# Two-layer graph network in fp32 on one core: another set-up of the first bias, of W0's low part and of graph 1's input

## The diff under test

The three rows of bk are no longer spread to 128 partitions by the DMA: they are loaded as three lines of 256 from ScalarE's queue, and one product with ones, in plain fp32, sums and spreads them into a PSUM bank, from where ScalarE copies the sum. W0's low part is made by VectorE in place of GpSimd. Graph 1's input is loaded in two halves with a semaphore each; ScalarE makes the high part of each half and GpSimd the low part. The products of graph 1's tiles 0 and 1 take both tiles in turn, the passes with the input's high part first, chunk by chunk, then those with its low part.

```diff
-        bk0_rows = x1_bv_flat[:, 0:3 * D]
+        bk0_lines = x1_bv_flat[0:3, 0:E]
+        ones = x1_bv_flat[0:3, T * D - P:T * D]
...
+        BK0_SPREAD = ps[5]
...
 # SyncE
-            load(bk0_rows, bk0.to_broadcast([P, 3 * D]), bk0_loaded)
             load(bv0_row, bv0.to_broadcast([P, D]), ab_loaded)
             load(ab_col, ab.to_broadcast([P, 1]), ab_loaded)
-            load_xt(1, 1)
+            second = x_t[1].rearrange("(p c) n -> p c n", c=C)
+            load(xt[:, 1, 0, :], second[:, 0, :], xt1_loaded)
+            load(xt[:, 1, 1, :], second[:, 1, :], xt_loaded[1])
...
 # TensorE, first_step
+                pe.wait_ge(bk0_loaded, 16)
+                pe.matmul(BK0_SPREAD[:, 0:E], ones, bk0_lines, start=True, stop=True).then_inc(bk0_spread, 1)
                 xw(at, range(T), ("w0s",))
...
 # TensorE, in xw: the bank is shared with tile 3
+                        elif at.is_step(-2) and t == 3 and n == 0:
+                            pe.wait_ge(bias_step, 1)
...
+            def second_xw(at):
+                wait(pe, y2_lo_ready, at.tile(1, 1))
+                for part, parts_ready in ((x1t_hi, xt_hi_ready), (x1t_lo, xt_lo_ready)):
+                    for c in range(C):
+                        wait(pe, parts_ready, at.chunk(2, c))
+                        for t in (0, 1):
+                            to12, to0s = xw_banks(at, t)
+                            first, last = part is x1t_hi and c == 0, part is x1t_lo and c == C - 1
+                            for w in (w_hi, w_lo) if part is x1t_hi else (w_hi,):
+                                start = first and w is w_hi
+                                last12 = pe.matmul(to12[:, :], part[:, c, nodes(t)], w[:, c, 0:2 * D], start=start, stop=last)
+                                last0s = pe.matmul(to0s[:, 0:E], part[:, c, nodes(t)], w[:, c, 2 * D:2 * D + E],
+                                                   start=start, stop=last)
...
             def ahead_step(at):
-                xw(at, (0, 1))
+                second_xw(at)
                 layer1_weights(at)
...
 # ScalarE, step -2: between tile 0 and tile 1 of the evictions, and before the leaky relu
+                    if at.is_step(-2):
+                        act.wait_ge(bk0_spread, 1)
+                        act.activation(u0_bias[:, :], BK0_SPREAD[:, 0:E], ACT.Copy).then_inc(bias_step, 1)
...
+                if at.is_step(-2):
+                    for c in range(C):
+                        act.wait_ge(xt_loaded[1] if c else xt1_loaded, 16)
+                        act.activation(x1t_hi[:, c, :], xt[:, 1, c, :], ACT.Copy).then_inc(xt_hi_ready, T // C)
...
 # ScalarE's loads, after W1, W2 and Wv
+            load(x1_bv_flat[0:3, 0:D], bk0.rearrange("o (k d) -> (o k) d", k=3), bk0_loaded)
...
 # VectorE, after the attention columns' low part
+            dve.wait_ge(w0_hi_made, 1)
+            w0 = slice(2 * D, 3 * D)
+            split_lo(w_lo[:, :, w0], w_raw[:, :, w0], w_hi[:, :, w0]).then_inc(w0_split, 1)
             dve.wait_ge(ab_loaded, 16 * 2)
...
 # GpSimd
+            pool.memset(ones, 1.0)
+            pool.memset(bk0_lines[:, D:E], 0.0)
...
-            pool.wait_ge(w0_hi_made, 1)
-            w0 = slice(2 * D, 3 * D)
-            pool.tensor_tensor(w_lo[:, :, w0], w_raw[:, :, w0], plain(w_hi[:, :, w0]), ALU.subtract).then_inc(w0_split, 1)
-            pool.memset(u0_bias[:, D:E], 0.0).then_inc(bias_step, 1)
-            pool.wait_ge(bk0_loaded, 16)
-            pool.tensor_tensor(u0_bias[:, 0:D], bk0_rows[:, 0:D], bk0_rows[:, D:2 * D], ALU.add).then_inc(bias_step, 1)
-            pool.wait_ge(bias_step, 2)
-            pool.tensor_tensor(u0_bias[:, 0:D], u0_bias[:, 0:D], bk0_rows[:, 2 * D:3 * D], ALU.add).then_inc(bias_step, 1)
...
 # GpSimd, xt_split
-                x_hi, x_lo = (x1t_hi, x1t_lo) if at.is_step(-1) else (xt_hi, xt_lo)
+                if at.is_step(-1):
+                    for c in range(C):
+                        wait(pool, xt_hi_ready, at.chunk(2, c))
+                        pool.tensor_tensor(x1t_lo[:, c, :], xt[:, 1, c, :], plain(x1t_hi[:, c, :]),
+                                           ALU.subtract).then_inc(xt_lo_ready, T // C)
+                    return
```

More of the change, by code:

```diff
@@ L147, in gnn_two_layer_kernel @@
         xt0_loaded, ab_loaded, bk0_loaded = sem("xt0_loaded"), sem("ab_loaded"), sem("bk0_loaded")
+        xt1_loaded, bk0_spread = sem("xt1_loaded"), sem("bk0_spread")
         wqk_loaded, w1_loaded = sem("wqk_loaded"), sem("w1_loaded")
@@ L531, in layer1_weights @@
                 last.then_inc(m_done, 1)
+            def second_xw(at):
[11 more added lines that the diff above has]
+                                                   start=start, stop=last)
+                            if last:
+                                last12.then_inc(w12_done, 1)
+                                last0s.then_inc(w0s_done, 1)
             def ahead_step(at):
-                xw(at, (0, 1))
+                second_xw(at)
                 layer1_weights(at)
@@ L752, in _ @@
             dve.wait_ge(setup_step, layer0_steps - 1)
-            dve.wait_ge(bias_step, 3)
+            dve.wait_ge(bias_step, 1)
             dve.tensor_tensor(u0_bias[:, D:D + 1], bv0_dots[:, 2:3], ab_col, ALU.add).then_inc(setup_step, 1)
@@ L1052, in xt_split @@
             def xt_split(at):
-                x_hi, x_lo = (x1t_hi, x1t_lo) if at.is_step(-1) else (xt_hi, xt_lo)
+                if at.is_step(-1):
[4 more added lines that the diff above has]
+                    return
                 wait(pool, xt_loaded[at.slot(2)], at.loads(2))
[L1056 to L1059, removed]
+                wait(pool, w0s_done, at.done(1))
                 pool.sem_inc(passed, 1)
                 for c in range(C):
-                    split = hi(x_hi[:, c, :], xt[:, at.slot(2), c, :])
+                    split = hi(xt_hi[:, c, :], xt[:, at.slot(2), c, :])
                 split.then_inc(xt_hi_ready, T)
@@ L1065, in xt_split @@
                 for c in range(C):
-                    split = pool.tensor_tensor(x_lo[:, c, :], xt[:, at.slot(2), c, :], plain(x_hi[:, c, :]), ALU.subtract)
+                    split = pool.tensor_tensor(xt_lo[:, c, :], xt[:, at.slot(2), c, :], plain(xt_hi[:, c, :]), ALU.subtract)
                 split.then_inc(xt_lo_ready, T)
```

## The computation

```python
def L0(X, A):                                  # X 512x256, A 512x512, per graph
    Xw = X @ Wv + bv
    e = leaky_relu((Xw @ aw[:d])[None, :] + (Xw @ aw[d:])[:, None] + ab, 0.2)
    alpha = A * exp(e)
    transition = alpha / (alpha.sum(-1, keepdims=True) + 1e-12)
    H, Xk = 0, X
    for k in range(3):
        H = H + Xk @ Wk[k] + bk[k]
        Xk = transition @ Xk
    return relu(H)

def L1(x, A):
    q, k, v = x @ Wq.T + bq, x @ Wk.T + bk, x @ Wv.T + bv
    w = A * exp(q @ k.T)
    return (w / w.sum(-1, keepdims=True)) @ v

x = layernorm(x + L0(x, adj))
x = layernorm(x + L1(x, adj))
```

## The kernel as it stood

| | |
|---|---|
| median of 3 runs | 632.97 us (632.61 to 634.95) |
| profiled execution, its time | 632.94 us |
| profiled execution, its span | 631.2 us |
| PE busy | 617.6 us (98%) |
| DVE busy | 535.4 us (85%) |
| POOL busy | 363.2 us (58%) |
| ACT busy | 314.1 us (50%) |
| chain that ended last | PE 88%, DVE 6%, DMA 1%, ACT 1%, POOL 1% |

### One profiled run, no edit

One profiled execution on the slowest core, in us unless ns is written; L12 is line 12 of the kernel. 1 busy time (PEld: TensorE's weight loads), 2 busy tenths in 40 slices (PEclk: granted clock), 3 DMA queues, 4 the chain that ended last, 5 costly groups with the idle time before them and its releaser, 6 DMA issues.

```text
span 631.2 us, 12195 instructions
## 1 busy us (share of the span) xinstructions
PE 617.6 (98%) x4254; PEld 573.8 (91%) x4254; DVE 535.4 (85%) x1374; ACT 314.1 (50%) x648; POOL 363.2 (58%) x457
## 2 busy tenths in 40 slices
PE   7999999999999999999999999999999999999995
PEld 6898999999999999999999999999999999999984
DVE  6689888897989889798897888888788897888886
ACT  3554364555536545364554536545364554636534
POOL 3647274683837648284683737648284683834742
PEclk9999999999999999999999999999999999999998
DMA  8601201304031040400304022040400404020001
GB/s 273 219 35 62 74 0 43 126 2 167 2 110 58 1 168 2 166 3 32 137 1 168 1 88 82 2 168 1 159 9 19 150 1 167 2 79 22 35 1 68
DMA packets 12494, 45.74 MB, mean 72 GB/s; under 512 B 1552, under 2 KB 3600, under 8 KB 10384
## 3 DMA queue, kind: packets, MB, share of 16 engines
q1 hardware_dynamic: 11744, 44.18, 19.5%
q10 hardware_dynamic: 688, 0.79, 0.3%
HBM read 36.57 MB, written 8.39 MB: 71 GB/s over the span
## 4 chain that ended last, share of the span: by engine, by line
PE 88%; DVE 6%; DMA 1%; ACT 1%; POOL 1%; issue 1%; SPq 1%; POOLq 0%; DVEq 0%; ACTq 0%
PE bank L339 40%; PE bank L383 13%; PE bank L307 7%; PE bank L385 7%; PE bank L328 4%; PE bank L323 4%; PE bank L324 4%; PE bank L456 2%; PE bank L459 2%; PE bank L455 2%; PE bank L443 2%; DVE p_lo L721 1%; DMA xt<-in_x_t_dram 1%; DVE shared L777 1%; PE bank L396 1%
## 5 line engine op out<-in xcount | busy, mean ns | idle before, releaser
L339 PE MATMUL bank<-y_hi,alpha_hi 128*128 128x256 f32 (+1 forms) x512 | 144.8, 283 | 1.0 <-POOL alpha_lo L1089 0.7
L339 PE MATMUL bank<-y_hi,alpha_lo 128*128 128x256 f32 (+1 forms) x512 | 144.6, 282 | 0.0
L339 PE MATMUL bank<-y_lo,alpha_hi 128*128 128x256 f32 x512 | 144.2, 282 | 0.0
L1033 POOL TENSOR_SCALAR var<-mv 128x2 f32<-128x2 f32 x64 | 18.7, 293 | 174.3 <-DVE mv L874 158.5
L339 PEld LDWEIGHTS bank<-y_hi,alpha_hi 128*128 128x128 f32 x512 | 97.4, 190 | 2.9 <-DVE y_lo L721 0.9
L339 PEld LDWEIGHTS bank<-y_hi,alpha_lo 128*128 128x128 f32 x512 | 97.1, 190 | 0.6
L339 PEld LDWEIGHTS bank<-y_lo,alpha_hi 128*128 128x128 f32 x512 | 97.4, 190 | 0.0
L1089 POOL TENSOR_TENSOR alpha_lo<-alpha,alpha_hi 128x512 fp32r<-128x512 f32 x60 | 92.9, 1549 | 5.0
L607 ACT ACTIVATE xw<-bank 128x256 f32<-128x256 f32 x64 | 24.5, 382 | 120.2 <-PE bank L383 118.3
L339 PE MATMUL bank<-v_hi,p_hi 128*128 128x258 f32 x256 | 74.8, 292 | 0.2 <-DVE p_lo L721 0.2
L339 PE MATMUL bank<-v_hi,p_lo 128*128 128x258 f32 x256 | 72.4, 283 | 0.0
(11 more groups left out here) (132 smaller groups left out, 1802.6 us busy)
## 6 DMA issues: line engine op xcount, KB each, us to landing
adj_sb<-in_adj_t_dram SPq DMA_DIRECT2D x16, 1024.0 KB, 6.1
x_sb<-in_x_dram SPq DMA_DIRECT2D x16, 512.0 KB, 4.9
xt<-in_x_t_dram SPq DMA_DIRECT2D x15, 512.0 KB, 7.2
out_dram<-shared SPq DMA_DIRECT2D x15, 512.0 KB, 2.9
shared<-in_w_all_dram ACTq DMA_DIRECT2D x2, 256.0 KB, 4.2
xt<-in_x_t_dram SPq DMA_DIRECT2D x2, 256.0 KB, 3.5
out_dram<-shared SPq DMA_DIRECT2D x2, 256.0 KB, 2.4
x_bv<-in_bk_dram SPq DMA_DIRECT2D x1, 384.0 KB, 7.2
```

The lines of the kernel that those rows point to most:

```text
L339: last = pe.matmul(dst[:, 0:y.shape[-1]], a[:, j, nodes(t)], y[:, j, :], start=(j == 0 and n == 0), stop=(j == T - 1 and n == 2))
```

## Forecast, written ahead of the run

The prediction took the first 25 us, where TensorE waits for data, as the bound: of 1.5 us gained there, 0.57 + 0.7 = 1.27 us arrives, so 632.97 - 1.3 = 631.7 us, range 630.4 to 633.2.

## Measured

Run time stayed within half a per cent, down by 0.16%.

The kernel after the change takes 632.22 us (median of 22 runs, 631.92 to 633.25), the kernel before 633.06 us (22 runs, 632.1 to 635.32). The ratio is 0.9984 with a 95% interval of 0.9977 to 0.9991: about 1.0 us faster (0.6 to 1.5), within the forecast range of 630.4 to 633.2 us. The profiled execution after took 632.52 us against 632.94 before, so this pair of traces holds only 0.42 us of it.

The account below looks back on a forecast made before the run.

Parts of the forecast that it names:

- the input leaves the path: Start of graph 1's products: bound by graph 0's transposes, no more by GpSimd's 3.71 us; begin at 15.75, not 17.32 us.
- ab, the attention bias, come earlier: DMA queue at the start: without bk's 384 KB ahead, ab, on which VectorE waits 1.29 us, lands about 1 us sooner.
- the transposes 0.7 us sooner: TensorE, graph 0's attention column: transposes end near 15.8 us in place of 16.49, and alpha follows 0.7 us earlier.
- 0.5 us for the new product: TensorE ahead of W0's products: the new fp32 product puts about 0.5 us there, estimated from layer 1's weights (2.69 us).
- The other side: ScalarE's new work ahead of the leaky relu delays alpha about 1.5 us: 633.8 us; slower by over 0.5% got 0.03.
- The other limit: Graph 0's aggregation also needs the copies of layer 1's weights, ahead of which ScalarE had 0.57 us to spare.
- the forecast gain, 1.27 us: At graph 0's aggregation: 0.57 us spare ahead of the copies plus 0.7 us from alpha, less than TensorE's 1.5 us.

## Review

### Why the prediction was right in the time and wrong in a step of it

**The time.** Forecast were 631.7 us and no change beyond 0.5%; measured were 632.22 us and a ratio of 0.9984 (0.9977 to 0.9991). The forecast range, 630.4 to 633.2 us, also held no change at all, so the time alone says little on the steps. The main cause of the small gain: graph 1's input left the path, so that TensorE came to graph 0's aggregation 1.10 us sooner, but alpha, the aggregation's other input, then came last, and the change did not make alpha earlier. In the two profiled executions alpha's last low part is ready at 24.86 us before and 24.88 after; TensorE takes it at 25.38 before and 25.09 after. With only the new loading, splitting and order of products of graph 1's input (the input part alone) the kernel took 631.76 us (ratio 0.9976, 0.9966 to 0.9986), with only the new set-up of the bias and of W0's low part (the bias and W0 parts alone) 632.95 us (0.9994, 0.9985 to 1.0002).

**Everything follows the transposes.** From the start of the transposes of graph 0's attention column to the product that takes alpha's last source it is 9.25 us after the change (15.84 to 25.09), 9.25 with the input part alone (15.40 to 24.65), 9.24 with the bias and W0 parts alone (16.50 to 25.74), 9.23 without the product with ones (14.88 to 24.11) and 9.22 with the change's two new memsets on GpSimd moved behind the making of the identity matrix (16.33 to 25.55). Before, it was 9.54, for then graph 1's input held TensorE 0.29 us longer than alpha did. And the spans follow that product: 605.6, 605.3, 605.5, 605.6 and 605.6 us come behind it in these five.

**Right: the input leaves the path.** The prediction let graph 1 be bound by the transposes and no more by GpSimd's two splits. Its products do start at 16.25 us, 0.41 us behind the first transpose, with no wait for data. That is 1.07 us sooner than before, where 1.5 was forecast. The prediction also let ab, the attention bias, come earlier: VectorE uses it at 10.12 us, where it waited until 12.16.

**The step that failed: the transposes 0.7 us sooner.** The prediction put their end near 15.8 us and let alpha follow; they ended at 16.49 us in both kernels. It charged W0's products with 0.5 us for the new product, and they began 1.13 us later. Before:

```profile
5.12 1.43 PE L516 MATMUL bank<-w_hi,xt_hi 128*128 128x512 f32 x4 [0.22 <-ACT w_hi L712]
...
11.04 0.34 PE L385 MATMUL bank<-w_hi,xt_hi 128*128 128x258 f32 x1
```

After:

```profile
5.16 1.81 PE L522 MATMUL bank<-w_hi,xt_hi 128*128 128x512 f32 x4
...
12.17 0.39 PE L391 MATMUL bank<-w_hi,xt_hi 128*128 128x258 f32 x1
```

The term was too small: the product itself is 0.63 us, with 0.09 us more ahead of it, and beside the kernel without it W0's first product lost another 0.10, so 0.82 in all in place of 0.5. And 0.38 us that the prediction had at nothing came from W1's and W2's products: their first four took 1.65 us to the next group's start in place of 1.27. So the gain from ab was given back: u0, the sum of W0's product and the bias that the transposes need, waited no more for the DMA but for TensorE, whose last W0 product released the last u0 at 15.36 us. Without the product with ones (the sum of bk left out) the transposes started at 14.88 us and the kernel took 631.47 us, ratio 0.9969 (0.9957 to 0.9981).

**The first products run at half the clock for a while, and for how long differs.** In TensorE's timeline after the change, the products of W1 and W2 start 0.43 us apart at first:

```profile
5.75 1.22 PE L522 MATMUL bank<-w_hi,xt_hi 128*128 128x512 f32 x3
```

```profile
6.18 0.79 PE L522 MATMUL bank<-w_hi,xt_hi 128*128 128x512 f32 x2
```

The two lines are the same group, seen from 5.5 and from 6.3 us: its second product starts at 5.75 and its third at 6.18. At 512 columns that is the pace of 1.2 GHz; before, the second and third start at 5.69 and 5.92, 0.23 us apart, near 2.4 GHz. The trace's own records of the granted clock bear this out: the first of them, at full clock, begins at 5.64 us before and at 6.53 after. The stretch ahead of it has no record, so the profile's mean granted clock from 5 to 7 us reads 1.00 in both and hides it. What TensorE did ahead of it is much the same: 14 transposes of the identity matrix, begun at 1.66 us before and 1.82 after, and then the first of these products.

The record of full clock begins at 5.96 us with the input part alone, at 7.38 with the bias and W0 parts alone, at 5.96 without the product with ones, and at 7.40 with the two new memsets moved. In the three profiles in which more than two products begin ahead of that moment, those products start 0.43 us apart from the second on; behind it, in all six, they start near 0.23 us apart. So the start of the first group of four and that of the last are 4.99 to 5.71 us apart, and the change has put this stage on the path to alpha. The moment does not follow the warm-up: with the memsets moved the transposes of the identity matrix began at 1.66 us, as before the change, and the clock rose 1.76 us later than before. What sets it is not shown. The three late moments are those of the three kernels that hold the product with ones, though TensorE comes to it only at 11.5 us and later; with one profile of each kernel, chance and something in these kernels cannot be told apart. The moment of the rise could explain why the profiled pair is 0.42 us apart and the medians 0.84 us, but no run here shows how the medians divide.

The Trainium skill's page "TensorE: Matmul & The Clock Gate", in its part 1, gives 426.7 ns from start to start at 512 columns at the slow clock and 215.7 ns at the fast one, and says that one kernel's number of slow products differs from run to run. The traces agree with the first figure (0.43 us) and lie a little above the second (0.23 us); the number of products begun ahead of the rise was 1 before and 3 after, and 2 to 5 in the other four kernels, each seen once.

**The other side did not come.** ScalarE's new work (the bias copy and two high parts, 0.39 and 1.20 us) was feared to hold the leaky relu back. ScalarE waited 1.18 us for the transposes ahead of it, so it had that time to spare.

**The other limit was there, but another was tighter.** The copies of layer 1's weights had 0.57 us to spare behind TensorE; after the change they start at 23.75 us in place of 24.40 and wait for nothing. But the forecast gain, 1.27 us, was these 0.57 us plus 0.7 us for alpha, and alpha's own spare time, 0.29 us (9.54 less 9.25), was not in the sum. It was the tighter limit: with it, alpha 0.7 us sooner would have given 1.0 us (an estimate from the 9.25 us above). In the profiled pair alpha came no sooner, and 0.29 of the 0.42 us is that spare time. So the time came near the forecast without the sum being right; how far that is luck of the clock in the other runs is not shown.

### What to carry to other kernels

When a late input is taken from a join, look in the trace for when the join's other input was ready before: its unused time, less what passing on its signal takes (here about 0.3 of the 0.52 us was left), bounds the gain unless that input moves too. Work that leaves the DMA queue for TensorE isn't free where TensorE's own order leads to the next wait: with the bias rows out of the queue VectorE used ab at 10.12 us, in place of 12.16 before and 11.50 with the rows still in the queue, and the product with ones cost about 0.8 us of TensorE plus a copy ahead of u0. Undo the parts of a joint change one by one: here one half carried the gain and the other none. For a change of under 1 us, look in each trace at how far apart the first products start: here the clock rose between 5.64 and 7.40 us, and a mean over the stretch did not show it.

### What the runs showed of the hardware

The plain fp32 product with only 3 rows of 128 in its stationary operand and 258 columns took 0.63 us in two records, where an fp32r product of that width follows the last by 0.12 us. Three rows came no cheaper: the four fp32 products with 128 rows and 257 columns that make most of layer 1's weights took 1.74 us together before the change (21.68 to 23.42), 0.43 us each.

VectorE's copy of 128x4 elements (L742) took 1.16 us before and 0.17 us after. Before:

```profile
8.84 1.28 POOL L1020 TENSOR_TENSOR w_lo<-shared,w_hi 128x512 fp32r<-128x512 f32 x1 [7.24 <-ACT w_hi L714]
...
8.99 1.16 DVE L742 CAST w_hi<-shared 128x4 fp32r<-128x4 f32 x1
```

It ended at 10.15, with GpSimd's split of W0 (10.12); after the change GpSimd does nothing then. With only the bias and W0 parts changed, a sum of 128x1 on VectorE was held in the same way: it took 0.81 us beside GpSimd's split of graph 1's input and ended with its first half, at about 13.94 to 13.99, where it took 0.16 us with GpSimd idle. The Trainium skill's page "GPSIMD Engine Reference", section 1, Specifications, has GpSimd share its SBUF interfaces with VectorE, with contention for some of VectorE's instructions; the trace agrees.
